# First FFN fetched by gathers through a slot map, results written in place

### What does this kernel compute?

```python
x = x + 0.5 * ffn(layernorm(x))
x = x + attention(layernorm(x))        # which itself returns its input + z
x = x + 0.5 * ffn(layernorm(x))

def ffn(inputs):                       # what reaches the output
    residual = tokens = inputs.reshape(-1, H)
    tokens = layer_norm(tokens, ln_gamma, ln_beta)
    logits = tokens @ gate_weight.T
    top1 = argmax(logits)
    rank = number of earlier tokens with the same top1
    keep = rank < CAPACITY             # 256
    weight = softmax(logits)[top1] * keep
    dispatch[top1, rank] = tokens where keep
    h = gelu(einsum('ech,ehi->eci', dispatch, wi))
    expert_out = einsum('eci,eih->ech', h, wo)
    return residual + weight * expert_out[top1, slot]
```

### Which lines change?

The rows of the first FFN (residual, token, weight; 257 numbers) are stored in token order, one direct transfer per group. A map from slots to rows is built: for each tile, VectorE and GpSimd compare the ranks with a row of the slot numbers 0 to 255, and TensorE multiplies these one-hot tiles with the picked experts, marked with the tile number and the token's number in it. VectorE turns the sums into row numbers. GpSimd gathers the rows of each expert by them, two transfers per expert and eight experts' buffers, five experts ahead of the results. The result is written over the residual in the gathered row, and the whole row of 257 numbers is scattered back by the same indices. The buffer of slots is no longer emptied ahead of the first FFN (one buffer remains, for the second FFN, emptied after attention's first loads). TensorE gets filler matmuls between the routing's stages, 6 in place of 11 ahead of the experts. The splits of the weights are moved: ScalarE's for attention between the second and third group, VectorE's for attention and half the experts in between the experts; the split of one attention weight goes from GpSimd to VectorE. Buffers of the experts move to other places in SBUF.

```diff
-ROW_RES, ROW_ID, ROW_WT, ROW = D, 2 * D, 2 * D + 1, 2 * D + 2
+ROW_RES, ROW_TOK, ROW_WT, ROW_ID, ROW = 0, D, 2 * D, 2 * D + 1, 2 * D + 2
+TOKEN = slice(ROW_TOK, ROW_TOK + D)
+ROWG = 2 * D + 1
+POOL_HOTS = 2
+AHEAD = 5
 WAIT_YA, WAIT_YT = 5, 4
-WAIT_X, WAIT_ROWS, WAIT_X1 = 5, (11, 8), 10
+WAIT_X, WAIT_ROWS, WAIT_X1 = 5, (6, 8), 10
+WAIT_NORMS = 2, 5, 2, 1
 WAIT_O, WAIT_NORM, WAIT_PICK = 2, 16, 4
-ROW_LAST = 0
+ROW_LAST = 1
...
-        ein = [wqk[:, i * 2 * ROW:(i + 1) * 2 * ROW].rearrange("p (c r) -> p c r", c=2) for i in range(3)] + \
-            [sb("ein3", [P, 2, ROW])]
-        einT = wqk[:, 6 * ROW:6 * ROW + CAP]
+        ein = [shared[0][:, i * 2 * ROW:(i + 1) * 2 * ROW].rearrange("p (c r) -> p c r", c=2) for i in range(4)]
+        more_rows = (shared[NG - 1][:, 4 * ROW:8 * ROW],
+                     X[:, 0:9, :].rearrange("p t d -> p (t d)")[:, 0:4 * ROW])
+        ein_first = ein + [w[:, i * 2 * ROW:(i + 1) * 2 * ROW].rearrange("p (c r) -> p c r", c=2)
+                           for w in more_rows for i in range(2)]
+        def rows_of(E):
+            return ein_first[E] if E < NE else ein[E % 4]
+        einT = shared[2][:, NI * CAP:(NI + 1) * CAP]
...
+        def rank_rows(dve, g, ranks):
+            r, s, n = rt[0], R[0], GT
+            dve.wait_ge(s["rank_ps"], g + 1)
+            if g:
+                dve.wait_ge(s["rank_read"], g)
+            else:
+                dve.wait_ge(consts, 4)
+            nc.vector.tensor_tensor(r("rk", g)[:], ranks[:, 0:n, :], r.seen[:].unsqueeze(1).to_broadcast([P, n, NE]),
+                                    ALU.add).then_inc(rank_steps, 1)
+            dve.wait_ge(rank_steps, 2 * g + 1)
+            nc.vector.tensor_tensor(r.seen[:], ranks[:, n, :], r.seen[:], ALU.add).then_inc(s["rank_read"], 1)
+            nc.vector.tensor_tensor(r("rsel", g)[:], r("rk", g)[:], r("hot", g)[:], ALU.mult).then_inc(rank_steps, 1)
+            dve.wait_ge(rank_steps, 2 * g + 2)
+            nc.vector.tensor_reduce(r("rank", g)[:], r("rsel", g)[:], AX.X, ALU.add).then_inc(rank_set, 1)
+        def hot_ranks(eng, engine, g, tiles, done):
+            eng.wait_ge(rank_set, g + 1)
+            if g:
+                eng.wait_ge(map_ps, g)
+            for j in tiles:
+                ins = engine.tensor_scalar(at_rank[:, j, :], slots[:], rt[0]("rank", g)[:, j:j + 1], None, ALU.is_equal)
+            ins.then_inc(done, 1)
+        def token_pieces(pool, g):
+            hot, t = rt[0]("hot", g), slice(g * GT, (g + 1) * GT)
+            pool.wait_ge(R[0]["hot_ready"], g + 1)
+            if g >= 2:
+                pool.wait_ge(map_ps, g - 1)
+            nc.gpsimd.tensor_tensor(pieces[g % 2][:, :, :, 0], hot[:], bc(tile1[:, t], NE), ALU.mult)
+            nc.gpsimd.tensor_scalar(pieces[g % 2][:, :, :, 1], hot[:], tokid[:, 0:1], None, ALU.mult) \
+                .then_inc(pieces_set, 1)
...
         def dve_expert_out(dve, E):
-            rows, par = ein[E % 4], E % ERING
-            if E >= ERING:
+            rows, par = rows_of(E), E % ERING
+            if E >= NE:
                 dve.wait_ge(eres_out[par], 32 * (E // ERING))
-            nc.vector.tensor_copy(eid[par][:], rows[:, :, ROW_ID]).then_inc(eid_ready, 1)
+            if E >= NE:
+                nc.vector.tensor_copy(eid[par][:], rows[:, :, ROW_ID]).then_inc(eid_ready, 1)
             for c in range(2):
                 dve.wait_ge(down_ps, 2 * E + c + 1)
+                result = rows[:, c, ROW_RES:ROW_RES + D] if E < NE else eres[par][:, c, :]
                 nc.vector.scalar_tensor_tensor(
-                    eres[par][:, c, :], DNS[c][:, 0:D], rows[:, c, ROW_WT:ROW_WT + 1],
+                    result, DNS[c][:, 0:D], rows[:, c, ROW_WT:ROW_WT + 1],
                     rows[:, c, ROW_RES:ROW_RES + D], ALU.mult, ALU.add).then_inc(eres_ready, 1)
         def pool_expert_out(pool, E, target):
-            pool.wait_ge(eid_ready, E + 1)
+            if E >= NE:
+                pool.wait_ge(eid_ready, E - NE + 1)
             for c in range(2):
+                at_row = row_at[:, c, E:E + 1] if E < NE else eid[E % ERING][:, c:c + 1]
+                result = rows_of(E)[:, c, 0:ROWG] if E < NE else eres[E % ERING][:, c, :]
                 pool.wait_ge(eres_ready, 2 * E + c + 1)
                 nc.gpsimd.indirect_dma_start(
-                    out=target, out_offset=bass.IndirectOffsetOnAxis(eid[E % ERING][:, c:c + 1], 0),
-                    in_=eres[E % ERING][:, c, :], in_offset=None, bounds_check=NT * P - 1,
+                    out=target, out_offset=bass.IndirectOffsetOnAxis(at_row, 0), in_=result, in_offset=None,
+                    bounds_check=NT * P - 1,
                     oob_is_err=False).then_inc(eres_out[E % ERING], 16)
+        def pool_gather(pool, e):
+            if e >= 6:
+                pool.wait_ge(ewi_split, 3)
+            for c in range(2):
+                nc.gpsimd.indirect_dma_start(
+                    out=ein_first[e][:, c, 0:ROWG], out_offset=None, in_=rows_dram[:, :],
+                    in_offset=bass.IndirectOffsetOnAxis(row_at[:, c, e:e + 1], 0), bounds_check=NT * P - 1,
+                    oob_is_err=False).then_inc(rows_in[e], 16)
...
+            sp.dma_start(wv[:], w_v).then_inc(watt_in, 16)
             sp.dma_start(wq, w_q).then_inc(watt_in, 16)
             sp.dma_start(wk, w_k).then_inc(watt_in, 16)
-            sp.dma_start(wv[:], w_v).then_inc(watt_in, 16)
             for e in range(NE):
                 sp.dma_start(ewo[e][:], wo[e].rearrange("(i p) d -> p i d", p=P)).then_inc(ew_in[e], 16)
             for g in range(NG):
+                sp.wait_ge(R[0]["tok_done"], g + 1)
                 sp.wait_ge(R[0]["x_done"], g + 1)
-                sp.dma_start(x1t[:, g * GT:(g + 1) * GT, :], rt[0]("row", g)[:, :, ROW_RES:ROW_RES + D]) \
-                    .then_inc(R[0]["stored"], 16)
-            sp.wait_ge(R[0]["tok_done"], NG)
-            for e in range(NE):
-                sp.dma_start(ewi[e], wi[e]).then_inc(ew_in[e], 16)
+                sp.wait_ge(weight_set, g + 1)
+                sp.dma_start(rowst[:, g * GT:(g + 1) * GT, :], rt[0]("row", g)[:, :, 0:ROWG]) \
+                    .then_inc(rows_stored, 16)
+                for e in range(2 * g, 2 * g + 2):
+                    sp.dma_start(ewi[e], wi[e]).then_inc(ew_in[e], 16)
             sp.wait_ge(R[0]["logit_ps"], NG)
             sp.dma_start(wos, w_o.rearrange("(a p) d -> p a d", p=P)).then_inc(wo_in, 16)
-            sp.wait_ge(wqk_lo, 2)
-            sp.wait_ge(R[0]["stored"], 16 * NG)
-            sp_experts(sp, 0)
-            empty_slots(1)
...
-            def scatter(g):
-                pool.wait_ge(R[0]["x_done"], g + 1)
-                pool.wait_ge(R[0]["dest_ready"], g + 1)
-                route_scatter(pool, 0, g)
-            for g in range(NG):
-                route_rstd(pool, 0, g)
-            pool.wait_ge(disp_emptied[0], 16 * (SLOTS // P // 4))
-            for g in range(NG):
-                scatter(g)
-            pool.wait_ge(wv_hi, 1)
-            nc.gpsimd.tensor_tensor(wvl[:], wv[:], wvh[:].bitcast(F32), ALU.subtract).then_inc(wv_lo, 1)
-            pool.wait_ge(R[0]["stored"], 16 * NG)
+            def hot_tiles(g):
+                token_pieces(pool, g)
+                hot_ranks(pool, nc.gpsimd, g, range(GT - POOL_HOTS, GT), hots_pool)
+            route_rstd(pool, 0, 0)
+            route_rstd(pool, 0, 1)
+            pool.wait_ge(slots_ready, 1)
+            route_rstd(pool, 0, 2)
+            hot_tiles(0)
+            route_rstd(pool, 0, 3)
+            hot_tiles(1)
+            hot_tiles(2)
+            hot_tiles(3)
+            pool.wait_ge(row_at_ready, 1)
+            pool.wait_ge(rows_stored, 16 * NG)
+            for e in range(AHEAD):
+                pool_gather(pool, e)
             for e in range(NE):
-                pool_expert_out(pool, e, x1_dram[:, :])
-            pool.wait_ge(disp_emptied[1], 16 * (SLOTS // P // 4))
+                pool_expert_out(pool, e, rows_dram[:, :])
+                if e + AHEAD < NE:
+                    pool_gather(pool, e + AHEAD)
...
+            for stage, g in ((norm, 0), (stats, 2), (norm, 1), (pick, 0), (stats, 3), (weigh, 0), (final, 0), (norm, 2), (pick, 1),
+                             (norm, 3), (weigh, 1), (final, 1), (pick, 2), (weigh, 2), (rank, 2),
+                             (pick, 3), (weigh, 3), (hots, 2), (rank, 3), (hots, 3)):
                 stage(g)
...
             def split_up(e):
                 dve.wait_ge(ewi_rounded, e + 1)
                 nc.vector.tensor_tensor(ewi_lo[e][:], ewi[e], ewi_hi[e][:].bitcast(F32), ALU.subtract) \
                     .then_inc(ewi_split, 1)
-            experts(0, lambda E: dve_expert_in(dve, E), lambda E: None, lambda E: dve_expert_out(dve, E))
+            def rows_of_slots():
+                dve.wait_ge(map_ps, NG)
+                for c in range(2):
+                    nc.vector.tensor_copy(slot_map[:, c, :, :].rearrange("p e k -> p (e k)"),
```

(181 more changed lines are left out.)

16 lines of the change are left out of this document (4 added, 12 removed).

### Where does the old version spend its time?

The page is one execution under the profiler, slowest core; times in us unless marked ns, Lnnn a source line. Parts: engine busy times, 40 slices in busy tenths (PEclk is TensorE's granted clock), DMA queues, the critical chain, the costliest instruction groups (busy, mean ns, idle before and its releaser), DMA issues.

```text
span 735.9 us, 16019 instructions
## 1 busy us (share of the span) xinstructions
PE 685.0 (93%) x5506; PEld 539.7 (73%) x5506; DVE 523.4 (71%) x1394; ACT 526.2 (72%) x1601; POOL 372.3 (51%) x254
## 2 busy tenths in 40 slices
PE   5881998999999999999999999999999999999893
PEld 3840976777777777777777777777777777786493
DVE  6870535867888788778878787888778777875351
ACT  2660325798888888887888888888888888884131
POOL 4676352445444474646446654644474546444243
PEclk9565899899999999999999999999999999999897
DMA  9972250000000000010001000100000000000230
GB/s 257 322 245 65 69 175 16 16 15 2 1 1 1 28 33 2 1 31 31 1 1 48 6 1 2 38 2 1 17 10 1 2 16 7 1 2 19 75 87 26
DMA packets 37519, 30.78 MB, mean 42 GB/s; under 512 B 3994, under 2 KB 34413, under 8 KB 37440
## 3 DMA queue, kind: packets, MB, share of 16 engines
q1 hardware_dynamic: 32192, 23.14, 10.9%
q0 software_dynamic: 4096, 5.94, 2.4%
q10 hardware_dynamic: 1152, 0.69, 0.3%
HBM read 15.40 MB, written 18.97 MB: 47 GB/s over the span
## 4 chain that ended last, share of the span: by engine, by line
PE 79%; POOL 5%; DVE 5%; issue 4%; DMA 4%; ACT 2%; POOLq 0%; DVEq 0%; SPq 0%; ACTq 0%
PE Z L1295 15%; PE PT L1267 15%; PE SC L1252 13%; PE SC L1235 6%; PE SC L1236 4%; PE SC L1237 4%; POOL disp L364 4%; PE PJ L1309 2%; PE PJ L1313 2%; PE PJ L1310 2%; PE SC L1275 2%; PE SC L1277 2%; PE SC L1276 2%; PE PJ L425 2%; ACT shared L790 2%
## 5 line engine op out<-in xcount | busy, mean ns | idle before, releaser
L665 POOL TENSOR_TENSOR shared<-shared,rsum 128x1024 f32<-128x1024 f32 x128 | 239.9, 1894 | 211.6 <-DVE rsum L1006 211.6
L790 ACT ACTIVATE shared<-SC,nbias 128x256 f32<-128x256 f32 x512 | 234.7, 481 | 67.1 <-DVE nbias L997 67.1
L997 DVE TENSOR_REDUCE nbias<-SC 128x2 f32<-128x512 f32 x256 | 160.3, 684 | 9.6 <-PE SC L1252 8.7
L1267 PEld LDWEIGHTS PT<-ident,shared 128*128 128x128 f32 x1008 | 117.4, 141 | 20.3 <-issue 5.0
L1267 PE MATMUL PT<-ident,shared 128*128 128x128 f32 x1008 | 131.5, 274 | 0.0
L790 ACT ACTIVATION_READ_ACCUMULATOR shared<-SC,nbias 128x1 f32 x512 | 109.2, 213 | 0.0
L1013 DVE COPY X<-PT 128x512 f32<-128x512 f32 x125 | 85.4, 683 | 5.1 <-PE PT L1267 5.0
L800 ACT ACTIVATE X<-PT 128x512 f32<-128x512 f32 x125 | 80.0, 640 | 11.6 <-PE PT L1267 11.6
L1252 PE MATMUL SC<-kTh,qTh 64*128 64x256 f32 x512 | 79.5, 306 | 0.4 <-DVE yTl L979 0.2
L1006 DVE RECIPROCAL rsum<-sums 128x4 f32<-128x4 f32 x128 | 22.7, 177 | 73.4 <-ACT shared L790 73.4
L1252 PE MATMUL SC<-kTh,qTl 64*128 64x256 f32 x512 | 72.8, 280 | 0.0
(11 more groups left out here) (230 smaller groups left out, 1443.6 us busy)
## 6 DMA issues: line engine op xcount, KB each, us to landing
disp<-empty SPq DMA_DIRECT2D x8, 516.0 KB, 6.6
wqk<-disp SPq DMA_DIRECT2D x12, 258.0 KB, 2.8
X<-in_x_dram SPq DMA_DIRECT2D x4, 512.0 KB, 7.7
ewo<-in_wo_dram SPq DMA_DIRECT2D x8, 256.0 KB, 7.7
x_dram<-shared SPq DMA_DIRECT2D x4, 512.0 KB
X<-in_wi_dram SPq DMA_DIRECT2D x8, 256.0 KB, 6.5
shared<-x_dram SPq DMA_DIRECT2D x8, 256.0 KB, 3.1
out_dram<-r_row SPq DMA_DIRECT2D x7, 256.0 KB, 2.5
```

The source lines that it names most:

```text
L665: nc.gpsimd.tensor_tensor(v, v, bc(rsum[q][:], SEQ), ALU.mult).then_inc(prob_ready, 1)
L790: ins = nc.scalar.activation(prob[u % 4][:, h, c, :], SC[u % 2][h][:, c * SEQ:(c + 1) * SEQ], ACT.Exp, bias=nbias[u % 4][:, k:k + 1], accu ...
L997: nc.vector.tensor_reduce(nbias[u % 4][:, 2 * h:2 * h + 2], SC[u % 2][h][:].rearrange("p (c k) -> p c k", c=2), AX.X, ALU.max, negate=True ...
L1267: ins = nc.tensor.transpose(banks[h][:, j * SEQ + c * P:j * SEQ + (c + 1) * P], prob[u % 4][:, h, c, j * P:(j + 1) * P], ident[:])
```

### How long did it take before?

| what | before |
|---|---|
| time, median of 3 runs | 738.69 us (737.77 to 740.9) |
| profiled execution: its time / its span | 737.66 us / 735.9 us |
| mean granted TensorE clock | 0.95 |
| busy PE / DVE / ACT / POOL | 93% / 71% / 72% / 51% |
| share of POOL's scatters (line 364) in the chain that ended last | 4% of the whole span |
| granted clock from 20 to 45 us / from 50 to 55 us / from 60 to 70 us | 0.50 / 1.00 / 0.50 |
| PE busy from 60 to 70 us | 0.00 us of 10 |
| mean share of the DMA engines from 10 to 50 us | 0.88 to 1.20 in every stretch read |

### What did the forecast say?

GpSimd was taken to bound the kernel where the change acts: indices at about 50 us, 41 us of transfers, then landing and waits end the stage at about 94 instead of 108.3 us, giving 724.5 us, from 718 to 732 us.

### Faster or slower?

Run time went down by 1.2%.

The changed kernel takes 728.97 us (median of 4 runs, 728.41 to 731.29), against 739.04 us for the kernel before (median of 4): the ratio is 0.9877, with a 95% interval of 0.986 to 0.9893. The forecast was 724.5 us with a range of 718 to 732 us.

The account below looks back on a forecast made before the run.

Parts of the forecast that it names:

- GpSimd bounds the kernel before; the experts start late because of the scatters.: First FFN before: 32 token scatters every 1.3 us until 66.90 us, then landing and read-back; first expert only at 72.0 us.
- After the change, 32 transfers at 1.3 us follow the row numbers, 41 us to the last issue, and it lands some 2.15 us later.: First FFN after: 16 gathers and 16 result scatters on GpSimd, last issued at about 90 us, landed at about 94 us.
- the sum: First FFN: indices at about 50 us plus 41 us of transfers, landing and waits; its end moves from 108.3 to about 94.
- TensorE's chain is shorter than GpSimd's.: First FFN's experts: rows in at about 55 us plus 34 us as before is 89 us, against about 94 us.
- The routing ends at 44.2 us as before and the map adds 6 us, so the row numbers come at about 50 us; fillers may raise the clock and give a microsecond or two.: Routing and map: last compares, map matmuls and index arithmetic add about 6 us; fillers give a microsecond or two at most.
- the forecast 50 us: End of routing and map: the time at which the indices for the gathers were expected, about 50 us.
- 6 us had been put: Map behind the routing: last six compares, last map matmuls and index arithmetic on the path, about 6 us.
- Attention and the second FFN are untouched.: Behind the first FFN: nothing changes in attention and the second FFN but buffer places; no gain or loss counted.
- the 14 us that had been forecast for this stage: First FFN: last result landed at about 94 us in place of 108.3 us, a gain of 14 us.

### Where the prediction held and where it failed

The main cause of the gain is the number of GpSimd's indirect transfers, at about 1.3 us each: the change takes away 16 of 48. The last one is issued at 99.05 us in place of 106.15 us, although the first can start only behind the finished map, at 56.52 us in place of 26.02 us. That this pace held up the experts before is shown by the old kernel with 16 of its 32 token scatters left out: attention started 17.4 us earlier (99.00 against 116.37 us), and the kernel took 717.84 against 738.42 us. The pace is that of the issuing and not of the data: from 55 to 70 us before, token scatters followed one another every 1.28 us while the DMA share (the number before the last) was 0.03 to 0.06.

```profile
55.00:60.00 5.00, 0.72 (x2) 0.00 (x0) 0.39 (x1) 0.44 (x1) 3.78 (x5) 0.81 0.06 16
60.00:65.00 5.00, 0.00 (x0) 0.00 (x0) 0.00 (x0) 0.00 (x0) 3.78 (x5) 0.50 0.06 16
65.00:70.00 5.00, 0.00 (x0) 0.00 (x0) 0.00 (x0) 0.00 (x0) 4.38 (x4) 0.50 0.03 8
```

That it sets the end of the first FFN after the change is shown by issuing all gathers ahead of the results: the experts then had their last result 5.3 us sooner (91.8 against 97.1 us; 1.8 us of that came from a routing that was earlier in that run), and the kernel took 729.64 us, no less than the changed kernel's 728.97 us. The moved weight splits and the dropped emptying of the slot buffer were not run alone; what they are worth is not shown.

- *GpSimd bounds the kernel before; the experts start late because of the scatters.* Right, by the run just told.
- *After the change, 32 transfers at 1.3 us follow the row numbers, 41 us to the last issue, and it lands some 2.15 us later.* Right but for small terms: 42.5 us from the first issue to the last, and 2.34 us to land. The first gather was issued 1.1 us behind the row numbers, which the sum put at nothing. It also waited for the store of the last group's rows, which the sum left out; that store landed at 55.56 us, 0.15 us behind the row numbers. By the Trainium skill, page "DMA: Bandwidth & Descriptors", section "Anatomy of one DMA — SWDGE (gpsimd) path", a transfer issued by GpSimd takes about 2.0 us plus its bytes over 436 GB/s. Worked out from that page as an estimate, 128 rows of 257 numbers (131,584 bytes) need 2.30 us and 128 rows of 128 numbers 2.15 us. The traces agree for the last result scatter, 2.34 us after and 2.15 us before, but the last token scatter before, with rows of 258 numbers, landed in 2.11 us, and gathers after took 2.70 and 2.93 us.
- *TensorE's chain is shorter than GpSimd's.* Right: with all rows gathered early the results were ready at 91.8 us, 7 us ahead of the last scatter at 98.74 us.
- *The routing ends at 44.2 us as before and the map adds 6 us, so the row numbers come at about 50 us; fillers may raise the clock and give a microsecond or two.* This is the step that failed. The row numbers came at 55.4 us. The fillers were taken for a small gain and were a loss of 4.7 us: without them the kernel took 724.25 against 728.97 us, and the row numbers came at 50.8 us. They stand in TensorE's program order ahead of the work that the map waits for; the five in the second group ran 7.56 us, largely at a granted clock of 0.50, that is at 1.2 GHz, and the third group's transposes started at 34.69 us, against 28.12 us without fillers. What came with them, a clock of 0.88 and 0.80 from 30 to 40 us and logits of 2.34 in place of 3.56 us, was worth less. By 40 us the clock was at 0.50 again. That the 50.8 us without fillers lie so near the forecast 50 us is in part luck, as two terms were off in opposite ways. The last group's ranks came at 47.2 us, where the kernel before had them at 43.4 us:

```profile
43.17 0.22 DVE L346 TENSOR_REDUCE r_rank<-r_rsel 128x8 f32<-128x64 f32 x1
```

From the ranks to the row numbers it took 3.6 us, with and without fillers, where 6 us had been put. The map's compares and matmuls for the earlier groups stand ahead of the last ranks in the programs of VectorE and TensorE; how much of the delay is theirs was not taken apart.

- *Attention and the second FFN are untouched.* Right up to the first expert of the second FFN, which starts 577.0 us behind attention's first projection before and 577.2 us after. From attention's first projection to the end it was 619.5 us before and 617.1 us after, 2.4 us in the change's favour. The old kernel with half the scatters, which runs the old code there, needed 615.9 us for the same part, so the changed code is not needed for this difference. About half of it lies in the second FFN's experts, 33.4 against 32.1 us up to the last result scatter: in the profile before, the granted clock is 0.84, 0.50 and 0.80 in the two-microsecond stretches from 695 to 701 us, and after it is 1.00 at the corresponding place. The other half lies behind the issue of that scatter, 9.2 against 7.8 us. Why either differs is left open.

So the sum is: first expert 10.3 us earlier, 3.4 us lost again since GpSimd still had 28 of its 32 transfers to issue by then and set the pace (with plain loads in place of the gathers the stretch from the first expert to the last result scatter took 33.0 in place of 37.4 us), 6.9 us earlier at attention. That is half of the 14 us that had been forecast for this stage. The time came nearer to its forecast, 10.1 us of gain, because the rest, 3.2 us by the medians and 2.4 us in the profiled runs, came from behind attention's start; that part is luck, and with the 6.9 us alone the kernel would have taken about 732 us, the upper end of the forecast range. Without its fillers the routing gave 11.6 us at attention's start (104.77 against 116.37 us) and 14.2 us of time, again with part of it from behind attention's start.

### What carries over to other kernels?

Where one engine issues indirect transfers at a fixed pace, count them: whether they gather or scatter, and whether the rows are 128 or 257 numbers wide, mattered little here, their number and the moment when the first can start decided. Transfers that could start during the routing were half hidden (15 of the 32 token scatters were issued before the last slots were known at 44.2 us); a scheme with fewer of them that all wait for the last index gains only the difference. A filler matmul is work in program order: put it only where TensorE would wait for longer than the filler takes at the lower clock, and look in the trace for what the next stage's inputs were waiting on.

### What did the hardware show?

- A GpSimd indirect transfer of the first FFN held GpSimd for 0.97 to 1.04 us in most cases, and 1.43 us at most, in the kernels before and after: for rows of 128, 257 and 258 numbers, and for gathers as for scatters; with the gap of 0.30 us behind it that makes about 1.3 us of GpSimd's time for each. The Trainium skill, page "Perfetto Trace Analysis", section "DMA Instruction — SWDGE (GPSIMD)", says that the profiler's end of such an instruction is when its descriptors are written and not when the data have moved; the trace agrees, since the gather issued at 63.33 us has a row of 1.12 us and was waited for until 66.26 us.
- With all gathers issued ahead of the results, result scatters issued while VectorE ran a 128x1024 subtraction took 1.83 and 1.64 us in place of 0.98 us:

```profile
86.93 1.83 POOL L550 DMA_INDIRECT rows_dram<-shared,row_at  x1 [0.30 <-DVE shared L538]
89.06 0.98 POOL L550 DMA_INDIRECT rows_dram<-shared,row_at  x1 [0.30 <-issue]
90.34 1.64 POOL L550 DMA_INDIRECT rows_dram<-shared,row_at  x1 [0.31 <-DVE X L538]
```

```profile
86.69 1.22 DVE L1071 TENSOR_TENSOR wol<-r_tokT,woh 128x1024 fp32r<-128x1024 f32 x1
...
89.91 1.22 DVE L1073 TENSOR_TENSOR wvl<-wv,wvh 128x1024 fp32r<-128x1024 f32 x1
```

Both scatters ended 0.85 us behind the end of the subtraction (88.76 against 87.91 us, 91.98 against 91.13 us). Two more scatters of this run and four of the run with plain loads in place of the gathers, each issued while such a subtraction ran, took 1.34 to 1.84 us and ended 0.84 to 0.86 us behind it. In the changed kernel a scatter that began together with such a subtraction, both at 86.60 us, took only 1.02 us. The times fit a scatter that is held until a subtraction already running has ended; no run took the subtractions away, so this is not shown.
